# A first graph stage with VectorE's multiply-add ahead of all statistics and the scaled rows in a ring of four

**Profiler page.** One profiled execution on the slowest core, in us unless ns is written; L12 is line 12 of the kernel. 1 busy time (PEld: TensorE's weight loads), 2 busy tenths in 40 slices (PEclk: granted clock), 3 DMA queues, 4 the chain that ended last, 5 costly groups with the idle time before them and its releaser, 6 DMA issues.

```text
span 4866.5 us, 57360 instructions
## 1 busy us (share of the span) xinstructions
PE 3027.0 (62%) x10425; PEld 1696.6 (35%) x10425; DVE 3244.2 (67%) x14187; ACT 2536.7 (52%) x6095; POOL 2063.9 (42%) x1962
## 2 busy tenths in 40 slices
PE   3666666666666664555772342775555577688886
PEld 1333333333333343222431342443444333233332
DVE  4555555555555557886998863798666599666665
ACT  2566656656566563444773122676666477433332
POOL 2333333333333332557740277771254675033333
PEclk7777767777777776776996665898676799899998
DMA  1322333333333333443541574453333344222221
GB/s 60 103 101 98 105 106 106 99 114 121 121 116 115 116 119 122 135 130 94 156 137 50 185 226 133 125 154 107 114 127 117 105 144 141 83 61 66 64 64 42
DMA packets 236149, 545.26 MB, mean 112 GB/s; under 512 B 45857, under 2 KB 102894, under 8 KB 235986
## 3 DMA queue, kind: packets, MB, share of 16 engines
q1 hardware_dynamic: 174386, 418.89, 26.2%
q0 software_dynamic: 61600, 124.68, 8.9%
HBM read 289.21 MB, written 261.51 MB: 113 GB/s over the span
## 4 chain that ended last, share of the span: by engine, by line
PE 42%; DVE 28%; issue 14%; ACT 8%; POOL 5%; DMA 2%; DVEq 1%; SPq 0%; ACTq 0%; POOLq 0%
PE PS L1161 39%; DVE st L731 10%; POOL t L572 5%; DVE BUF L870 4%; DVE mv L740 4%; ACT BUF L1432 3%; PE PS L1176 3%; ACT BUF L1454 1%; ACT BUF L1536 1%; DVE BUF L931 1%; DVE nwt L914 1%; DVE rs L916 1%; ACT BUF L1446 1%; DVE nwt L912 1%; ACT gring L1577 1%
## 5 line engine op out<-in xcount | busy, mean ns | idle before, releaser
L572 POOL DMA_INDIRECT t<-BUF,sci x600 | 627.9, 1046 | 902.9 <-ACT BUF L1432 477.5
L1454 ACT ACTIVATE BUF<-BUF,nm,rs 128x128 f32<-128x128 f32 x1184 | 471.4, 485 | 678.2 <-PE PS L1161 665.6
L1161 PE MATMUL PS<-BUF,whT 128*128 128x512 f32 x1476 | 724.5, 629 | 67.4 <-DVE BUF L955 59.5
L1176 PE MATMUL PS<-ident,BUF 128*128 128x128 f32 x2952 | 434.7, 292 | 516.9 <-DMA BUF<-t 126.3
L1161 PE MATMUL PS<-bias,ones 3*128 3x512 bf16 x492 | 268.3, 545 | 733.8 <-DVE BUF L870 586.9
L1161 PE MATMUL PS<-BUF,ident 128*128 128x512 f32 x884 | 595.7, 803 | 164.7 <-ACT BUF L1432 164.7
L731 DVE BATCH_NORM_STATS2 st<-PS 128x6 f32<-128x128 f32 x1384 | 290.6, 282 | 608.6 <-PE PS L1161 600.8
L587 POOL TENSOR_TENSOR BUF<-BUF,gam_b 128x1024 f32<-128x1024 f32 x98 | 229.7, 2343 | 1040.0 <-ACT BUF L1454 1039.9
L537 POOL DMA_INDIRECT S<-t,srci x600 | 583.7, 973 | 189.1 <-issue 182.7
L731 DVE BATCH_NORM_STATS2 st<-BUF 128x6 f32<-128x128 f32 x2952 | 604.5, 276 | 16.8 <-DMA BUF<-in_x_dram 3.8
L1176 PEld LDWEIGHTS PS<-ident,BUF 128*128 128x128 f32 x2952 | 350.2, 149 | 716.4 <-issue 404.7
(11 more groups left out here) (207 smaller groups left out, 4983.1 us busy)
## 6 DMA issues: line engine op xcount, KB each, us to landing
t<-BUF SPq DMA_DIRECT2D x97, 520.0 KB, 2.7
BUF<-in_x_dram SPq DMA_DIRECT2D x97, 512.0 KB, 4.9
t<-BUF SPq DMA_DIRECT2D x97, 512.0 KB, 3.2
BUF<-t SPq DMA_DIRECT2D x97, 512.0 KB, 4.4
out_dram<-BUF SPq DMA_DIRECT2D x97, 512.0 KB, 5.2
BUF<-xs SPq DMA_DIRECT2D x75, 512.0 KB, 4.9
xs<-BUF SPq DMA_DIRECT2D x75, 512.0 KB, 6.4
BUF<-keep_d SPq DMA_DIRECT2D x50, 512.0 KB, 7.1
```

The source lines that it names most:

```text
L572: g_.indirect_dma_start(out=table[:, :], out_offset=bass.IndirectOffsetOnAxis(ap=sci[:, g * n + j:g * n + j + 1], axis=0), in_=rows(r)[:, ...
L1161: return te.matmul(o, a, b, start=start, stop=stop)
L1176: ins = te.transpose(o[:, j, :], source[:, j, :], ident[:, :])
L1454: ins = s.activation(dest[:, j, :], source[:, j, :], ACT.Identity, bias=nm1[:, r, j:j + 1], scale=rs1[:, r, j:j + 1])
```

**Old kernel.**

- time, median of 3: 4853.24 us (4852.98 to 4867.26)
- profiled execution: time, span: 4868.44 us, 4866.5 us
- busy, whole span: PE 3027.0, DVE 3244.2, ACT 2536.7, POOL 2063.9 us
- granted TensorE clock, mean: 0.775

**Reference program.**

```python
def layernorm(x): return (x - mean(x)) / sqrt(var(x) + 1e-5)
# layer 0: h1 = relu(segment_sum(x[src], dst) @ W.T) + x;  out = layernorm(h1) * gamma + beta
# layer 1: attention over the incoming edges (zero without edges)
# layer 2: hn = layernorm(x) * gamma + beta; out = hn @ W_self + mean_of_neighbours(hn) @ W_neigh + b
# layer 3: a GRU cell on the sum of messages, for the first 50000 nodes
for layer in (L0, L1, L2, L3):
    x = layernorm(x + layer(x))
```

**Patch.** The stages on VectorE are put in another order: `third`, then statistics 3, statistics 1, and statistics 2 last; the small factors of lag 7 go ahead of those of lag 4. On ScalarE the root of statistics 3 goes ahead of the other roots. The scaled rows xn have four buffers in place of two (two at A_ as before, two in the last 16 rows of BUF, which this stage didn't use), so ScalarE's `xn` waits for the sum four steps back, not two. The work of each engine is the same.

```diff
--- before.py
+++ after.py
@@ -257,6 +257,10 @@
         X_, O_, A_ = 0, 32, 65
         A2_, A3_, M_ = 81, 97, 113
         OW = flat(BUF[:, 32:65, :])[:, 0:R * W * DF].rearrange("p (r t d) -> p r t d", r=R, t=W)
+
+        def xn_ring(r):
+
+            return ring(A_, r) if r < 2 else ring(M_, r)
 
         def wrow(r):
 
@@ -583,7 +587,7 @@
                 r = g % R
                 pool.wait_ge(*qa.done("xn", g))
                 hold()
-                row = ring(A_, r % 2)
+                row = xn_ring(r)
                 g_.tensor_tensor(row, row, gam_b[:, :].unsqueeze(1).to_broadcast([P, W, D]), ALU.mult)\
                     .then_inc(st["gm"], 1)
 
@@ -873,18 +877,18 @@
             pipeline(dve, q.steps, [
                 (1, rc_stage(q, "rc1", "sq1", sd1, rs1)),
                 (1, nm_stage(q, "nm1", "rc1", mv1, rs1, nm1)),
+                (7, rc_stage(q, "r3", "sq3", sd2, rs2)),
+                (7, nm_stage(q, "nm2", "r3", mv3, rs2, nm2)),
                 (4, inverse),
                 (4, shift),
                 (4, factors),
-                (7, rc_stage(q, "r3", "sq3", sd2, rs2)),
-                (7, nm_stage(q, "nm2", "r3", mv3, rs2, nm2)),
-                (3, bn_stage(q, "bn2", st2, lambda r: wide(2 * (r % 2)), lambda g, r: q.done("y", g))),
-                (3, ag_stage(q, "ag2", "bn2", st2, mv2)),
+                (6, third),
+                (6, bn_stage(q, "bn3", st3, O3, lambda g, r: q.done("x3", g))),
+                (6, ag_stage(q, "ag3", "bn3", st3, mv3)),
                 (0, bn_stage(q, "bn1", st1, lambda r: ring(X_, r), lambda g, r: q.moved("ldx", g, r))),
                 (0, ag_stage(q, "ag1", "bn1", st1, mv1)),
-                (6, third),
-                (6, bn_stage(q, "bn3", st3, O3, lambda g, r: q.done("x3", g))),
-                (6, ag_stage(q, "ag3", "bn3", st3, mv3))])
+                (3, bn_stage(q, "bn2", st2, lambda r: wide(2 * (r % 2)), lambda g, r: q.done("y", g))),
+                (3, ag_stage(q, "ag2", "bn2", st2, mv2))])
             finish(dve, "AB")
 
             finish(dve, "G0")
@@ -1239,7 +1243,7 @@
                     yo = wide(2 * (r % 2))[:, a, :]
                     mm(yo, ones3[:, :], bias3[:, 0:1, :].to_broadcast([3, 4, D]), True, False)
                     mm(yo, ident[:, :], ring(X_, r)[:, a, :], False, False)
-                    ins = mm(yo, ident[:, :], ring(A_, r % 2)[:, a, :], False, True)
+                    ins = mm(yo, ident[:, :], xn_ring(r)[:, a, :], False, True)
                 ins.then_inc(st["y"], 1)
 
             def trW(g, r):
@@ -1475,9 +1479,9 @@
 
             def xn(g, r):
                 act.wait_ge(*q.done("nm1", g))
-                if q.old(g, 2):
-                    act.wait_ge(*q.done("y", g - 2))
-                rows_by(ring(A_, r % 2), ring(X_, r), g, r, "xn")
+                if q.old(g):
+                    act.wait_ge(*q.done("y", g - R))
+                rows_by(xn_ring(r), ring(X_, r), g, r, "xn")
 
             def roots(g, r):
                 act.wait_ge(*q.done("ag2", g))
@@ -1508,9 +1512,9 @@
                 (5, copy(q, "ev", "tr", lambda r: ring(A2_, r % 2), wide(4), "yw", 2)),
                 (4, hn),
                 (7, x3),
+                (6, root(q, "sq3", "ag3", sd2, var(mv3))),
                 (0, root(q, "sq1", "ag1", sd1, var(mv1))),
-                (3, roots),
-                (6, root(q, "sq3", "ag3", sd2, var(mv3)))])
+                (3, roots)])
             finish(act, "AB")
             act.wait_ge(*V.at("one0"))
             first_layer("L0")
```

**Effect.** Change in run time: -12.9%.

The changed kernel takes 4230.98 us (median of 4 runs, 4228.89 to 4233.06), against 4857.84 us for the kernel before in the same runs. The ratio is 0.8708, 95% interval 0.8691 to 0.8724. The profiled execution has a span of 4229.0 us.

What follows compares the result with a forecast made beforehand. The prediction took the first stage to be bound by PE and VectorE taking turns, 17.86 us a step; 98 x (17.86 - 12.1) = 564 us less gave 4290 us, 8 times in 10 between 4200 and 4480.

Steps and rivals of the forecast that it cites:

- The ring of PE and VectorE: First stage: PE's product waits 6.2 us a step for VectorE's multiply-add; moved ahead of the statistics, it runs under PE's sum.
- The ring of four: First stage, ScalarE: four buffers for the scaled rows end its wait for the sum two steps back; no size given.
- PE's clock: First stage: shorter gaps should mostly keep the clock high; PE's work estimated at 7.6 us a step at the high level throughout.
- The time of a step: First stage, 98 steps: each was to fall from 17.86 us to 12.1 us, 564 us less in all.
- the round trip through the roots: First stage: about 1 us a step on top of VectorE's own 10.04 us.
- The way to the other side: First stage: PE's clock stays low and the next rows' load ends last; step 18 us, kernel 4870 us; slower 0.02.
- The later stages: The stages after the first: they were to stay unchanged in time.

**Why the prediction was right, and which of its terms were off.**

The main cause: VectorE's multiply-add stood behind statistics that waited for PE's sum, and PE's next product waited for that multiply-add, so the two engines took turns. In the kernel before, PE stood 6.2 us in each step of 17.86 us for it. With the multiply-add first and four buffers for the scaled rows, and nothing else changed, the kernel took 4237.3 us, against 4861.2 us for the kernel before beside it; the whole change takes 4231.0, against 4857.8. So these two edits make the gain. What the rest of the new order adds, 6 us by these times, is not clear of the spread of the runs.

**The ring of PE and VectorE.** The prediction said that PE waits for the multiply-add behind the statistics, and that the multiply-add's operands are there early enough for it to run under PE's sum. Right: in the changed kernel it runs from 606.17 to 608.3 us, the sum from 603.0 to about 607.5, and PE's wait for it is gone from the trace.

**The ring of four.** The prediction said that four buffers for the scaled rows let ScalarE stop waiting for the sum two steps back, and gave this no price. This step was missing. Alone the ring of four changes nothing (4862.8 us, ratio 0.9999), which hides its worth: with the multiply-add moved and two buffers the kernel took 4584.6 us, 277 us less than before, and the two more buffers then bring another 347 us, to 4237.3. With two buffers a second ring holds: scaled rows (3.2 us of ScalarE), copy of the transposes (1 us), PE's product, PE's sum, and then the scaled rows that may overwrite the buffer this sum has read. ScalarE waited 4.1 us and PE 3.3 us in each step of 14.9 us. How the 347 us divide between the opened ring and PE's clock, which rose from 0.74 to 0.88 with it, wasn't isolated. That ring was hidden behind the first one; so the price of one edit depends on whether the other is there.

**The time of a step.** The prediction took 12.1 us, above ScalarE's own 10.85 us, out of caution over the clock; no row gives the 1.25 us between them. It was 11.2 us in the middle of the stage and 1071/97 = 11.0 us from the first last scaling to the last. The forecast of 4290 us missed by 59 us, and it is the sum of errors that partly cancel: the step of after was taken too long by about 1 us (some 100 us in all), the one of before too long too, at 17.86 us for all 98 steps where these averaged 1690/97 = 17.4 us (some 45 us the other way), and the stage filled 19 us sooner, which the sum left out. Last, the forecast counted from 4853 us, and the profiled execution of before, whose steps these are, took 4868, 15 us more (100 - 45 + 19 - 15 = 59).

**What bounds the step now.** Not ScalarE alone, though it is busy 97% of the time: with two of its eight rows of the last scaling left out, 0.8 us a step, the kernel took 4214.3 us, 17 us less and not 75. With VectorE's multiply-add shortened in the same way as well it took 4183.3 us. In an undisturbed step, 54 of 62, ScalarE's work (10.9 us) and the ring of VectorE's list and ScalarE's roots are nearly equal in length: with ScalarE's work shortened, ScalarE waited for VectorE in 49 of some 62 steps, and most steps stayed at 10.8 to 11.1 us. The prediction named both engines and put about 1 us for the round trip through the roots on top of VectorE's 10.04 us of work. The sum is near what was measured, its second term is not what it was taken for. From the end of VectorE's last aggregate to the first factor made from ScalarE's roots there is 0.82 us in one step (604.69 to 605.51), but from 604.85 on VectorE does other small factors in it, which its 10.05 us of work count already. What VectorE's list has on top are mostly the waits of its aggregates for its own statistics, 29.0 us in 700 or 0.46 us a step, and short gaps. That the sum came out is partly luck. In the other 8 steps of the 62, 12.5 to 13.8 us long, PE at the low clock level sets the length: ScalarE's copy waits for its transposes.

**PE's clock.** The prediction said that shorter gaps would mostly keep it at the high one of its two levels. In the main right: 0.90 of full speed in the middle of the stage, against 0.72. PE's work in a step shrank from 11.7 to 9.2 us, not to the 7.6 us that was estimated for the high level throughout. That estimate was too low itself: in a step with a granted clock of 1.00 from end to end PE worked 8.3 us (609.5 to 617.8 us). The rest comes from steps that ran in part at 0.50. After gaps of 2.5 us or more the clock still fell in places, and with two buffers and a gap of 3.3 us in each step it stayed at 0.74. The Trainium skill, page "TensorE: Matmul & The Clock Gate", section "What's actually happening", says that the low level is the default and that activity releases it. The traces agree as far as they go: 0.50 in the 8.7 us of work after a gap of 2.5 us, 1.00 in the 6.5 us of work after one of 1.1 us. How much of the gain is due to the clock alone wasn't isolated. What the low level still costs can be estimated: the 8 long steps are together 19 us longer than as many steps of 10.9 us, so about 30 us over the stage (the one with the late load counted in). In the other steps PE has 1.1 to 2.9 us to spare and isn't what ends last.

**The way to the other side.** The load of the next rows was named as what could end last on every step. It didn't: VectorE waited for it 3 times, 2.5 us, in 700 us of the changed kernel. It is near, though: with less work on ScalarE and VectorE it was 24 times and 14.8 us. The later stages kept their length, as forecast: the first stage ended 638.2 us earlier and the span was 637.5 us shorter.

**What to carry to other kernels.**

In a pipeline where each engine goes through a fixed list, look for a stage that another engine needs early and that stands behind a stage which waits for that same engine: the two then take turns, and moving one line of the list, with no instruction made faster, was worth 277 us here. Before pricing an edit, write down the next ring as well, with its buffers: a deeper ring of buffers that measures as nothing alone (ratio 0.9999 here) was worth 347 us once the first ring was open. An engine that is busy 97% of a stage need not be its only bound: shorten it and see what the wait behind it becomes. And look at the steps one by one before dividing a stretch by their number: here 54 of 62 kept one length, which ScalarE and VectorE set, and 8 were 1.6 to 2.9 us longer, where PE's clock was low.

**What the runs showed of the hardware that was not expected.**

With two buffers for the scaled rows, PE's gap of 3.3 us in each step went with a mean granted clock of 0.74, against 0.72 in the kernel before with gaps of 6.2 us; I had expected a gap half as long to leave it mostly high. In one step of that kernel the gap itself (716.8 to 720.2 us) was still granted 1.00, and the clock was at 0.50 from 722 to 728 us, in the middle of PE's work, so that the first half of the sum took 3.48 us and the second 1.98 us. With gaps of 1.1 to 2.9 us the mean was 0.90, and there too the fall came in some steps only: 33 of the 62 gaps from 400 to 1100 us were 2.5 us or longer, and 8 steps were lengthened by a low clock.
